# First deformable convolution: images mixed in halves of TensorE, half sums turned in nine blocks, the second row addition done by the contraction

### Which function is being tuned?

```python
offset = conv3x3(x, off_w, off_b); mask = sigmoid(conv3x3(x, mask_w, mask_b))
py = off[:, :, 0] + gy + (ky - 1);  px = off[:, :, 1] + gx + (kx - 1)
val = bilinear_sample(x, py, px) * mask          # per tap k: (B, C, 9, H, W)
out = einsum('bckhw,ock->bohw', val, conv_w)     # then batch norm, ReLU, added to x
```

### What does the change do?

1. A row product uses half of the array's rows, one image each (64 rows, 128 columns), twice per tap; `img_t` has no zero blocks any more. The products go in two sets, four taps and five.
2. VectorE weighs in two instructions instead of three and adds four rows to two; the second addition is dropped. The two half sums lie beside one another in `halves` (two buffers).
3. A tile's half sums (9 taps x 2 images x 2 rows x 32 channels) are turned in nine blocks of 128 x 128 into two PSUM banks, in three groups (4, 3, 2 blocks); before, six blocks of 96. The third group reuses the first group's bank.
4. ScalarE takes the three groups (512, 384, 256 columns of 128 partitions; before, twice 384 of 96). The order in its loop and in TensorE's is new.
5. The convolution contracts 128 rows in which each weight stands twice, five steps instead of three. These weights are loaded inside the position-loading loop by eight DMAs.

```diff
+IMG_TAP = ROWS4 * C
+TAP_SETS = (range(0, 4), range(4, TAPS))
...
+        halves = tile_data[:, 2 * B * TAPS * 2 * C:4 * B * TAPS * 2 * C].rearrange("p (u n) -> p u n", u=2)
+        MIX = [psum[:, 0:2, :], psum[:, 2:6, :].rearrange("p (b a) n -> p b (a n)", b=B)]
+        OUT_BANK = 7
+        TURNED = ((6, range(0, 4)), (7, range(4, 7)), (6, range(7, TAPS)))
...
 # SyncE, position loads
+                if m == 3:
+                    row_tap = C * C
+                    for par in range(2):
+                        for first, taps in ((0, range(par, TAPS, 2)), (5 - par, range(1 - par, TAPS, 2))):
+                            for s in range(2):
+                                rows = slice(2 * C * par + C * s, 2 * C * par + C * (s + 1))
+                                src = bass.AP(conv_w.tensor, taps.start * row_tap, [[C, C], [2 * row_tap, len(taps)], [1, C]])
+                                sp.dma_start(conv_w_rows[rows, first:first + len(taps), :], src).then_inc(conv_w_loaded, 16)
...
 # VectorE
+            def weigh_rows(n, g):
+                v.wait_ge(rows_mixed, 2 * n + g + 1)
...
+                v.tensor_tensor(
+                    mixed_pair.rearrange("p (b k n) -> p b k n", b=B, k=TAPS)[:, :, mine, :]
+                    .rearrange("p b k (j c) -> p b (k j) c", c=C), mixed,
+                    weights.to_broadcast([P, B, len(taps) * ROWS4, C]), ALU.mult).then_inc(weighed, 1)
             def halve_rows(n):
+                v.wait_ge(weighed, 2 * n + 2)
+                wait(v, l0_sample_turned, 3 * (n - 1))
+                rows = mixed_pair.rearrange("p (n j c) -> p n (j c)", n=B * TAPS, j=ROWS4)
+                v.tensor_tensor(halves[:, n % 2, :].rearrange("p (n c) -> p n c", c=2 * C), rows[:, :, 0:2 * C], rows[:, :, 2 * C:4 * C],
+                                ALU.add).then_inc(l0_samples, 1)
-            def sample_rows(n):
-                v.wait_ge(halved, n + 1)
...
-                v.tensor_tensor(sampled_pair, mixed_pair[:, 0:HALF], mixed_pair[:, HALF:2 * HALF], ALU.add)\
-                    .then_inc(l0_samples, 1)
...
 # ScalarE
+            def take_vals(n, g):
+                act.wait_ge(l0_sample_turned, 3 * n + g + 1)
                 wait(act, l0_outs, n // 2)
+                bank, chunks = TURNED[g]
+                act.activation(l0_val[n % 2][:, chunks.start:chunks.stop, :], psum[:, bank, 0:P * len(chunks)].rearrange("p (c n) -> p c n", n=P),
+                               ACT.Identity).then_inc(l0_vals, 1)
...
                 for n in range(TILES):
+                    if n >= 2:
+                        take_vals(n - 2, 1)
+                        take_vals(n - 2, 2)
+                    if n >= 3 and n % 2:
+                        take_outs((n - 3) // 2)
+                    if n >= 1:
+                        take_vals(n - 1, 0)
                     if n + 2 < TILES:
                         distances_x(n + 2)
                         hats_x(n + 2)
...
 # TensorE
+                for i, k in enumerate(TAP_SETS[g]):
+                    for b in range(B):
+                        mine = slice(W * b, W * b + W)
+                        last = pe.matmul(MIX[g][:, b, IMG_TAP * i:IMG_TAP * (i + 1)], hat_x[n % 2][mine, k, :],
+                                         img_t[mine, 2 * n + k // 3:2 * n + k // 3 + ROWS4, :].rearrange("p y n -> p (y n)"),
+                                         start=True, stop=True)
...
+            def turn_0(n, g):
+                if g == 0:
+                    pe.wait_ge(l0_samples, n + 1)
+                    wait(pe, l0_vals, 3 * n)
+                if g == 1:
                     wait(pe, l0_outs_read, n // 2)
+                if g == 2:
+                    pe.wait_ge(l0_vals, 3 * n + 1)
+                bank, chunks = TURNED[g]
+                for i, c in enumerate(chunks):
+                    last = pe.transpose(psum[:, bank, P * i:P * i + P], halves[:, n % 2, P * c:P * c + P], ident[:, :])
+                last.then_inc(l0_sample_turned, 1)
             def convolve_0(m):
+                pe.wait_ge(l0_vals, 6 * m + 6)
+                if m == 0:
+                    pe.wait_ge(conv_w_loaded, 16 * 8)
+                for i in range(5):
                     for u in range(2):
                         for b in range(B):
+                            c = i + 4 * b
+                            rows = slice(P // 2 * b, P // 2 * (b + 1)) if c == 4 else slice(0, P)
+                            last = pe.matmul(psum[QUARTER[B * u + b], OUT_BANK, TAP3:TAP3 + P], conv_w_rows[rows, c, :],
+                                             l0_val[u][rows, c, :], start=i == 0, stop=i == 4)
                 last.then_inc(l0_outs, 1)
             def sample_l0():
                 for n in range(TILES):
                     mix_rows(n, 0)
+                    if n >= 2:
+                        turn_0(n - 2, 1)
+                        turn_0(n - 2, 2)
+                    mix_rows(n, 1)
                     if n >= 3 and n % 2:
                         convolve_0((n - 3) // 2)
+                    if n >= 1:
+                        turn_0(n - 1, 0)
```

More of the change, by code:

```diff
@@ L39 @@
 TAP3 = 3 * P
-PAIR_TAP = ROWS4 * B * C
+IMG_TAP = ROWS4 * C
+TAP_SETS = (range(0, 4), range(4, TAPS))
 OFFS = 3 * TAPS
@@ L116, in build @@
         at += 2 * TAPS * CORNERS * C
-        img_t = arena[:, 0:IMG_ROWS * B * C].rearrange("p (y n) -> p y n", y=IMG_ROWS)
+        img_t = arena[:, 0:IMG_ROWS * C].rearrange("p (y n) -> p y n", y=IMG_ROWS)
         hat_x_odd = sb("hat_x_odd_or_band_images", [P, TAPS * P])
@@ L126, in build @@
         in_rows_off = work[:, (B + 1) * TILES * TAPS:(2 * B + 1) * TILES * TAPS]
-        weights_of_pairs = row_w.rearrange("p (t k j b) -> p t k j b", t=TILES, j=ROWS4, b=B)
+        weights_of_pairs = row_w.rearrange("p (t b k j) -> p t b k j", t=TILES, b=B, j=ROWS4)
         mixed_pair = work[:, 0:B * TAPS * ROWS4 * C]
@@ L182, in build @@
         sampled = sb("sampled", [P, 2, TAPS * C])
-        sampled_pair = sampled[:, :, :].rearrange("p b n -> p (b n)")
-        vals = sb("vals", [3 * C, 2, 3 * P])
+        vals = quads[0:3 * C, 1, 0:2 * TAP3].rearrange("p (b n) -> p b n", b=2)
         index_f = sb("index_f", [P, B * TILES + 4, TAPS])
         index_u = sb("index_u", [P, 4, TAPS], U32)
-        l0_val = [vals, quads[0:3 * C, 1, 0:2 * TAP3].rearrange("p (b n) -> p b n", b=B)]
+        l0_val = [quads[:, 1, at:at + TAPS * P].rearrange("p (c n) -> p c n", c=TAPS) for at in (0, TAPS * P)]
+        halves = tile_data[:, 2 * B * TAPS * 2 * C:4 * B * TAPS * 2 * C].rearrange("p (u n) -> p u n", u=2)
         ident = sb("ident", [P, P])
@@ L193, in build @@
         off_b_row = sb("off_b_row", [1, DEFORMS, OFFS])
-        conv_w_sb = [sb(f"conv_w_{d}", [3 * C, 3, C]) for d in range(DEFORMS)]
+        conv_w_rows = sb("conv_w_rows", [P, TAPS, C])
+        conv_w_1 = sb("conv_w_1", [3 * C, 3, C])
         affine = sb("affine", [C, 2])
@@ L275, in build @@
         dist_x = sem("dist_x_done"); hat_x_ready = sem("hat_x_ready"); rows_mixed = sem("rows_mixed")
-        weighed = sem("rows_weighed"); halved = sem("rows_halved")
-        l0_samples = sem("l0_samples"); l0_sample_turned = [sem(f"l0_sample_turned_{b}") for b in range(B)]
-        l0_vals = [sem(f"l0_vals_{b}") for b in range(B)]; l0_outs = sem("l0_outs"); l0_outs_read = sem("l0_outs_read")
+        weighed = sem("rows_weighed");
+        l0_samples = sem("l0_samples"); l0_sample_turned = sem("l0_sample_turned")
+        l0_vals = sem("l0_vals"); l0_outs = sem("l0_outs"); l0_outs_read = sem("l0_outs_read")
         far_steps = sem("far_steps"); far_index = sem("far_index"); far_cleared = sem("far_cleared")
@@ L282, in build @@
         conv_stat = sem("conv_stats_done")
-        conv_rep_loaded = sem("conv_rep_loaded"); stack_made = sem("stack_made")
+        conv_rep_loaded = sem("conv_rep_loaded"); conv_w_loaded = sem("conv_w_loaded"); stack_made = sem("stack_made")
         bands_crossed = sem("bands_crossed"); crossings_spread = sem("crossings_spread")
@@ L315, in build @@
                             if (dy == 1 or sy == 0) and (dx == 1 or sx == 0)]) for sy in range(2) for sx in range(2)]
-        N_CONST = 16 * (9 * (DEFORMS - 1) + 2 + 2 + QUARTERS + 2 + 1 + 2 + 2 * QUARTERS + 1)
+        N_CONST = 16 * (9 * (DEFORMS - 1) + 1 + 2 + QUARTERS + 2 + 1 + 2 + 2 * QUARTERS + 1)
         def wait(eng, semaphore, value):
@@ L340, in tile_place @@
             return t // QTILE, slice(P * (t % QTILE), P * (t % QTILE) + P)
-        MIX = [psum[:, 2 * ky:2 * ky + 2, :].rearrange("p a n -> p (a n)")[:, 0:3 * PAIR_TAP] for ky in range(3)]
-        TURN_BANK = (6, 7)
-        OUT_BANK = 6
+        MIX = [psum[:, 0:2, :], psum[:, 2:6, :].rearrange("p (b a) n -> p b (a n)", b=B)]
+        OUT_BANK = 7
+        TURNED = ((6, range(0, 4)), (7, range(4, 7)), (6, range(7, TAPS)))
         IMG_BANK = 4
@@ L421, in _ @@
                                      w[sy + dy, sx + dx]).then_inc(consts_loaded if d else off_w_loaded, 16)
```

(109 more changed lines are left out.)

### What does the profiler show before the change?

The page is one execution under the profiler, slowest core; times in us unless marked ns, Lnnn a source line. Parts: engine busy times, 40 slices in busy tenths (PEclk is TensorE's granted clock), DMA queues, the critical chain, the costliest instruction groups (busy, mean ns, idle before and its releaser), DMA issues. The chain is left out here.

```text
span 543.9 us, 10127 instructions; the slowest of 8 cores (534.5 to 543.9 us)
## 1 busy us (share of the span) xinstructions
PE 461.7 (85%) x3944; PEld 288.3 (53%) x3946; DVE 439.1 (81%) x589; ACT 363.3 (67%) x488; POOL 50.5 (9%) x121
## 2 busy tenths in 40 slices
PE   0794489999999999745679799999999996889994
PEld 0253368888888888513335455555555552323332
DVE  5935199999999999888569698888888887598885
ACT  2845666776676676446568668888888873677771
POOL 7967200000000000200000000000000000000000
PEclk9998599999999999958789999999999999999998
DMA  4213875355456452000320000000000000000000
GB/s 86 62 40 61 112 149 137 93 130 126 98 136 118 102 124 48 1 2 1 90 58 25 7 1 1 2 2 1 1 1 2 2 2 3 0 1 1 2 6 8
DMA packets 26812, 25.04 MB, mean 46 GB/s; under 512 B 5220, under 2 KB 25476, under 8 KB 26628
## 3 DMA queue, kind: packets, MB, share of 16 engines
q1 hardware_dynamic: 26756, 24.31, 21.1%
HBM read 20.74 MB, written 1.18 MB: 40 GB/s over the span
## 5 line engine op out<-in xcount | busy, mean ns | idle before, releaser
L771 DVE TENSOR_TENSOR and_products_or_weighted<-psum,tile_data 128x768 f32<-128x768 f32 x96 | 86.6, 949 | 16.9 <-PE psum L1672 14.3
L1845 PE MATMUL psum<-hat_x_odd_or_band_images,e_rows_or_l_or_quad_rows 64*128 64x192 f32 x768 | 90.9, 357 | 2.9 <-DVE tile_data L1087 1.9
L1672 PE MATMUL psum<-e_rows_or_l_or_quad_rows 128*128 128x256 f32 x288 | 67.3, 389 | 16.5 <-ACT e_rows_or_l_or_quad_rows L1333 14.4
L1845 PEld LDWEIGHTS psum<-hat_x_odd_or_band_images,e_rows_or_l_or_quad_rows 64*128 64x128 f32 x768 | 62.8, 192 | 29.6 <-issue 24.6
L1087 DVE TENSOR_TENSOR tile_data<-psum,quads 128x768 f32<-128x768 f32 x64 | 60.8, 953 | 19.5 <-PE psum L1845 19.3
L1672 PE MATMUL psum<-e_rows_or_l_or_quad_rows,hat_x_odd_or_band_images 128*128 128x256 f32 x288 | 69.1, 386 | 0.0
L1672 PEld LDWEIGHTS psum<-e_rows_or_l_or_quad_rows 128*128 128x128 f32 x288 | 55.1, 196 | 24.2 <-issue 14.5
L1464 ACT ACTIVATE quads<-psum,minus_band_rows 128x768 f32<-128x768 f32 x64 | 54.1, 897 | 19.7 <-PE psum L1807 19.7
L1672 PEld LDWEIGHTS psum<-e_rows_or_l_or_quad_rows,hat_x_odd_or_band_images 128*128 128x128 f32 x288 | 52.3, 190 | 9.4 <-issue 3.0
L1860 PE MATMUL psum<-tile_data,conv_rep 128*32 128x256 f32 x576 | 46.0, 394 | 4.4 <-DVE tile_data L1087 2.7
L779 DVE TENSOR_TENSOR and_products_or_weighted<-and_products_or_weighted 128x1152 f32<-128x1152 f32 x32 | 43.5, 1358 | 1.1
(11 more groups left out here) (242 smaller groups left out, 745.3 us busy)
## 6 DMA issues: line engine op xcount, KB each, us to landing
products_or_attention<-positions SPq DMA_DIRECT2D x30, 576.0 KB, 8.4
products_or_attention<-positions SPq DMA_DIRECT2D x4, 288.0 KB, 16.2
x_of_both_or_own_quarter<-in_x SPq DMA_DIRECT2D x4, 256.0 KB, 4.8
positions<-scratch SPq DMA_DIRECT2D x4, 256.0 KB, 2.7
products_or_attention<-products_or_attention SPq DMA_DIRECT2D x21, 32.0 KB, 1.8
e_rows_or_l_or_quad_rows<-e_rows_or_l_or_quad_rows SPq DMA_DIRECT2D x4, 132.0 KB
x_own_packed<-in_x_packed SPq DMA_DIRECT2D x1, 512.0 KB, 4.8
e_rows_or_l_or_quad_rows<-e_rows_or_l_or_quad_rows SPq DMA_DIRECT2D x4, 104.0 KB
```

The costliest lines, as they stand in the source:

```text
L771: v.tensor_tensor(out4, mixed, weights_of_pairs[:, n, 3 * ky:3 * ky + 3, :, :].rearrange("p k j b -> p k (j b)") [:, :, :, None].to_broadc ...
L1672: last = pe.matmul(MIX[ky][:, PAIR_TAP * kx:PAIR_TAP * (kx + 1)], hat_x[n % 2][:, 3 * ky + kx, :], img_t[:, 2 * n + ky:2 * n + ky + ROWS4, ...
L1845: last = pe.matmul(psum[:, 2 * m + side, UNIT // 4 * u:UNIT // 4 * (u + 1)], windows[mine, u, C * row:C * (row + 4)], hats[mine, u, :, :], ...
```

### How fast was the old version?

| what | value |
|---|---|
| time, median of 3 (lowest to highest) | 546.28 us (542.62 to 547.41) |
| the profiled execution's own time | 545.75 us |
| its span, slowest core (all cores) | 543.9 us (534.5 to 543.9) |
| busy in the span: PE / DVE / ACT | 461.7 / 439.1 / 363.3 us |
| stretch 100 to 120 us, in the changed loop: granted TensorE clock | 1.00 |
| row products L1672 (two groups, 288 records each) | 67.3 + 69.1 us |
| weighing L771 / halving L779 | 86.6 / 43.5 us |

### What happened to the run time?

The kernel now needs 6.7% more time.

The changed kernel took 583.0 us (median of 4, 581.28 to 592.98) against 545.5 us (median of 4) for the kernel before: ratio 1.0672, 95% interval 1.0633 to 1.0711, so 6.7% or about 37 us slower.

The account below looks back on a forecast made before the run. A closed loop on ScalarE was to bound the sampling loop at a mean of 5.1 us a tile: 30 × 0.15 = +4.5 us, about −3 for the last rounds, sum +1.5, giving 548 us, range 537 to 559.

Parts of the forecast that it names:

- no change: Whole kernel: time within 1% of the kernel before, chance 0.43; faster by over 1% 0.23, slower by over 1% 0.34.
- the convolution's time: TensorE's convolution, every second tile: ten steps of 0.11 us plus 0.28, 1.4 us, between last take and turn.
- strongest way to end slower: Sampling loop: hops cost more or the convolution's wider steps don't run four at once; at 5.4 us a tile, 557 us.
- dearer hops: Closed loop in the sampling loop: each hand-over costs 0.1 us more, one of two ways to 5.4 us a tile.
- the closed loop: Sampling loop: ScalarE's takes and TensorE's turns wait for each other; 4.6 us a tile, 5.7 with convolution, mean 5.1.
- VectorE's lighter work: VectorE in the sampling loop: second addition removed, 0.76 us a tile, about 4.1 us left; gain vanishes into waiting for ScalarE.
- the last two rounds: End of the sampling loop: no distances and hats, but three takes in sequence in the drain; about −3 us.
- TensorE's work: Sampling loop: mixing about 2.0 us, nine turns at 0.11 each, some 3.7 us a tile with the convolution.
- Two sums: Sampling loop: 36 half-height mixing passes at about 2.0 us a tile, and ScalarE's take of 512 columns at 0.53 us.

### Why was the prediction wrong?

Forecast were 548 us, 537 to 559, with "no change" as the likeliest; 583.0 us were measured.

**The step that failed: the convolution's time.** The convolution's contraction on TensorE was put at ten steps of 0.11 us plus 0.28, 1.4 us, as if all four output blocks of every step ran side by side. It took 3.54 us. In two of its five steps a matmul that contracts 64 rows (its height) for one image and a 128-row matmul for the other follow each other, and at every change of height the next one starts 0.33 us after the one before, where 24 passes of one height start within 0.79 us. This alternation of heights is the main cause of the slowdown. With nothing but the order changed, so that the 64-row matmuls come first and together, the convolution took 1.43 us and the kernel 550.4 us: about 32 of the 37 us came back (ratio to before 1.008 instead of 1.067). With all matmuls 128 rows high, in the order of the change (and some sums wrong by it), the kernel took 548.6 us. And with such an alternation, of 64 and 96 rows, put alone into the kernel before, that kernel took 582.3 and 583.9 us. The Trainium skill, "TensorEngine Tiling (Array Packing)", section "Key Properties", states that a change of tiling mode (how the array is divided), unlike a change of tile, drains TensorE. The trace agrees: 0.33 us between starts, where one pass lasts 0.27 to 0.29 us by the profile, whose ends of matmuls are modelled.

**The danger was named and priced too low.** The prediction's strongest way to end slower had the wider steps of the convolution not running four at once, but gave that, or dearer hops, only 5.4 us a tile and 557 us (its own sum gives 556). Measured: 6.19 us a tile (4.48 without, 7.89 with the convolution). The diff shows it: `rows = ... if c == 4 else ...` stands inside the innermost loop, eight costly starts each time, and the trace of the kernel before hints at what one costs when the array's division changes. In its view of waits, between 120 and 200 us, the weight loads waited for "issue" just where TensorE goes from full-width products to the 32-column blocks of the convolution and back (L1695 is the convolution, L1672 the products; columns: what waited, total us, times, longest):

```profile
PEld psum L1695 <- issue: 2.7, 8, 0.3
PEld psum L1672 <- issue: 1.6, 8, 0.2
```

**What held: the closed loop.** Forecast was that VectorE's lighter work (0.76 us a tile less) is not cashed, since a tile's first turn waits for the last take of the tile before, and ScalarE for that turn: 4.6 us in rounds without the convolution (measured 4.48), a mean of 5.1 with a convolution of 1.4 us. With the heights grouped, the mean was (4.49 + 5.82) / 2 = 5.15 us, against 4.98 before, and the kernel 4.9 us slower than before: 30 × (5.15 − 4.98) = 5.1 us. So the small part of the loss, about 5 us, has this size with the alternation gone. The forecast also took off 3 us for the last two rounds, and these did not show: from the last hats to the last outputs the profiled executions took 13.9 us before, 15.0 with the heights grouped and 13.4 with all matmuls 128 rows high. So that 548 us lies close to the 548.6 and 550.4 us of the kernels without the alternation is in part luck.

**What held only in part: whose loop it is.** The closed loop was put down to ScalarE. With the heights grouped, and an order in which ScalarE makes its distances and hats where it had waited and TensorE's turns come to suit, the tile stayed at 5.13 us (551.3 us). ScalarE still waited 21.7 us between 100 and 200 us, against 23.6 us with the heights grouped alone; TensorE was occupied 17.74 of 20 us and waited 0.56 us in a round for one take. So the limit is a chain between the two; what would shorten it is not shown. TensorE's work had been put at 3.7 us a tile; it is nearer 4.5: the mixing takes 1.16 + 1.39 us, not 2.0, the nine turns 1.4 us, not 1.0. Two sums do not come out of the rows they name: at 0.92 us for eight passes of 192 columns, 36 of 128 columns are 2.8 us, not 2.0, and 512 columns at 0.86 us for 768 are 0.57 us, not 0.53 (measured: 0.60). The mixing also brought changes of height of its own: twice a tile its 64 rows follow turns of 128 rows, and each time its first weight load came 0.17 us late (6.5 us in all, 39 times between 100 and 220 us). What these alone cost the kernel was not tested.

**VectorE.** Its three instructions of a tile, 1.23, 1.49 and 1.36 us, are the 4.1 us that were forecast, and its busy time fell by 27 us over the kernel. The work went as forecast; the time was set elsewhere.

### What carries over to other kernels?

Before counting small matmuls as running side by side, list the rows and columns of each in program order: here only neighbours of one division did, and one odd height inside the innermost loop took 2.7 of the 3.5 us of a contraction. Put the odd ones together (one change instead of eight gave back about 32 us here), or make them of the common height with other operands. And when work is taken off an engine that is full, ask what chain of hand-overs between the others becomes the next bound: here 5.15 us a tile against the 4.98 us that VectorE had allowed.

### What did the hardware show that was not expected?

- At a change of the height of matmuls, starts lay 0.33 us apart at 128 float32 columns, the same between 128 and 64 rows as between 96 and 64 rows, although the matmuls write different 32-partition blocks. In the weight loads it shows as 0.20 us of idle time put down to "issue", each time.
- Without changes, matmuls of 128 rows and 32 output columns cost little: 40 passes over 128 columns, in four blocks, in 1.30 us; with eight of them 64 rows high and grouped, 1.43 us.
- The granted clock was 1.00 in the loop before and after, though TensorE's busy time fell from 20.00 to 17.16 us in the same 20 us.
